# Fetching the chosen experts' factors by register address, and a new place for the router and the low-rank products

### What does this kernel compute?

```python
pooled = hidden_states.mean(axis=1)
h = relu(pooled @ gw1.T + gb1)
top_vals, top_idx = top_k(h @ gw2.T + gb2, 2)           # E = 8 experts
gates = softmax(top_vals)
def _svd_moe(x, Wm, U, S, V, b, idx, gates):            # R = 16
    main = einsum('bsd,od->bso', x, Wm)
    Ug, Sg, Vg = U[idx], S[idx], V[idx]
    xv  = einsum('bsd,bkrd->bksr', x, Vg)
    xvs = xv * Sg[:, :, None, :]
    eo  = einsum('bksr,bkor->bkso', xvs, Ug)
    return main + einsum('bkso,bk->bso', eo, gates) + b
```

### What was edited?

SP reads the index of each chosen expert into a register and fetches that expert's V, U and S of q, k and v by address: 16 transfers per group. XV becomes 24 fp32 products: for each tensor and half of the channels, one per sample, that give 32 rows (2 experts x 16) beside each other. POOL adds the two halves of the turned input back to fp32 (XP) and spreads the gates to the 32 rows of each sample (gown). The logits G(2,1) move from block three to the end of block two, G(2,2) and the products XV to the end of block four, on PE, DVE and ACT alike. V and U of all experts for q, k, v are no longer loaded or split.

```diff
 MIXTURE_ORDER pe:
-        ("OM", -1, 1), ("TC", 0, 1), ("QK", 1, 3), ("MT", 0, 3),
-        ("AV", 0, 2), ("S", 0, 3), ("G", 2, 1), ("V", 1, 0), ("TN", 0, 2), ("OUT", 0, 1), ("M", 1, 0),
+        ("OM", -1, 1), ("TC", 0, 1), ("QK", 1, 3), ("G", 2, 1), ("MT", 0, 3),
+        ("AV", 0, 2), ("S", 0, 3), ("V", 1, 0), ("TN", 0, 2), ("OUT", 0, 1), ("M", 1, 0),
...
-        ("AV", 0, 3), ("S", 1, 0), ("G", 2, 2), ("XV", 2, 0), ("TN", 0, 3), ("OUT", 0, 2), ("M", 1, 1),
-        ("OM", -1, 3), ("TC", 0, 3), ("XV", 2, 1), ("XV", 2, 2), ("MT", 1, 1),
+        ("AV", 0, 3), ("S", 1, 0), ("TN", 0, 3), ("OUT", 0, 2), ("M", 1, 1),
+        ("OM", -1, 3), ("TC", 0, 3), ("G", 2, 2), ("XV", 2, 0), ("XV", 2, 1), ("MT", 1, 1), ("XV", 2, 2),
 MIXTURE_ORDER act:
-        ("AV", 0, 1), ("SX", 0, 2), ("QK", 1, 2), ("G", 2, 0), ("TC", 0, 1), ("QK", 1, 3),
-        ("AV", 0, 2), ("SX", 0, 3), ("V", 1, 0), ("TC", 0, 2), ("G", 2, 1), ("V", 1, 1),
+        ("AV", 0, 1), ("SX", 0, 2), ("QK", 1, 2), ("G", 2, 0), ("TC", 0, 1), ("QK", 1, 3), ("G", 2, 1),
+        ("AV", 0, 2), ("SX", 0, 3), ("V", 1, 0), ("TC", 0, 2), ("V", 1, 1),
 MIXTURE_ORDER dve:
-        ("MX", 0, 3),
-        ("SX", 0, 3), ("G", 2, 1), ("TN", 0, 2), ...
+        ("G", 2, 1), ("MX", 0, 3),
+        ("SX", 0, 3), ("TN", 0, 2), ...
-        ("SX", 1, 0), ("G", 2, 2), ("XV", 2, 0), ("TN", 0, 3), ("OUT", 0, 2), ("M", 1, 1), ("OM", -1, 3),
-        ("TC", 0, 3), ("XV", 2, 1), ("XV", 2, 2), ("MX", 1, 1),
+        ("SX", 1, 0), ("TN", 0, 3), ("OUT", 0, 2), ("M", 1, 1), ("OM", -1, 3),
+        ("TC", 0, 3), ("G", 2, 2), ("XV", 2, 0), ("XV", 2, 1), ("MX", 1, 1), ("XV", 2, 2),
 MIXTURE_ORDER pool:
-        ("QM", 1, 0), ("QM", 1, 1), ("KM", 1, 0), ("KM", 1, 1), ("G", 2, 1), ("LN", 3), ("HB", 1),
+        ("QM", 1, 0), ("QM", 1, 1), ("XP", 2), ("KM", 1, 0), ("KM", 1, 1), ("G", 2, 1), ("LN", 3), ("HB", 1),
 PE, XV:
-                    for kc in range(KC):
-                        at = (slice(None), kc)
-                        products += split_products("vT_" + PROJ[n], at, g % 2, at, True)
-                    accumulate(ps[:, 0:GT], *products).then_inc(xv_filled.sem, 1)
+                        x_ready.wait(pe, g, 0)
+                        v_selected.wait(pe, g, 2 * G - 1)
+                    for kc in range(KC):
+                        for s in range(G):
+                            rows = v_sel[:, 2 * s:2 * s + 2].rearrange("p i (r c) -> p (i r) c", r=R)
+                            mm = nc.tensor.matmul(ps[2 * R * s:2 * R * (s + 1), 0:T],
+                                                  rows[:, :, n * KC + kc], x_plain[:, kc, s * T:(s + 1) * T],
+                                                  start=kc == 0, stop=kc == KC - 1, skip_group_check=True)
+                    mm.then_inc(xv_filled.sem, 1)
 DVE, G:
+                        u_selected.wait(dve, g, 2 * G - 1)
+                        xvs_ready.wait(dve, g - 1, 2)
+                        for i in range(3):
+                            nc.vector.tensor_scalar(w_sel[:, i], ps[:, G:2 * G], u_sel[g % 2][:, 3 * D + i:3 * D + i + 1],
+                                                    None, ALU.mult).then_inc(cT_ready.sem, 1)
 POOL, new:
+                def XP(g):
+                    low_ready.wait(pool, g, KC - 1)
+                    xv_filled.wait(pool, g - 1, 2)
+                    nc.gpsimd.tensor_tensor(x_plain[:], xnT[g % 2][:].bitcast(F32), xnT_low[g % 2][:].bitcast(F32), ALU.add
+                                            ).then_inc(x_ready.sem, 1)
 SP, new:
+                def select(g):
+                    top_ready.wait(sp, g, 1)
+                    xv_filled.wait(sp, g - 1, 2)
+                    v_filled.wait(sp, g - 2, 1)
+                    for s in range(G):
+                        for i in range(2):
+                            chosen = sp.value_load(topi[s:s + 1, i:i + 1], min_val=0, max_val=E - 1)
+                            at = slice((2 * s + i) * R, (2 * s + i + 1) * R)
+                            sp.dma_start(v_sel[:, 2 * s + i], A["v_sel"][chosen]).then_inc(v_selected.sem, 16)
+                            sp.dma_start(u_sel[g % 2][at], A["u_sel"][chosen]).then_inc(u_selected.sem, 16)
```

More of the change, by code:

```diff
@@ L50 @@
 NCOLS = 22
-MIXES, RESTS = 8, 7
+MIXES, RESTS = 5, 4
+SEL = G * 2 * R
+VSEL, USEL = 3 * KC * R, 3 * D + 3
 ROWS = ("bproj", "g2", "b2", "ob")
@@ L98 @@
 LINEAR_ONLY = ("ET", "EX", "TS", "TE", "GA", "OUT")
-MIXTURE_ONLY = ("HB", "G", "XV", "M", "MT", "MX", "KM", "OV", "OM")
+MIXTURE_ONLY = ("HB", "XP", "G", "XV", "M", "MT", "MX", "KM", "OV", "OM")
 FIRST_ORDER = dict(
@@ L306, in layer_event @@
             return LayerEvent(sem(f"{name}_lin"), sem(f"{name}_mix"), per_group)
-        hid, ident, upper, lower, plain, u_w = (k[n] for n in ("hid", "ident", "upper", "lower", "plain", "uT"))
+        hid, ident, upper, lower, plain, v_sel = (k[n] for n in ("hid", "ident", "upper", "lower", "plain", "v_sel"))
         wraw, wg, xvo_high, xvo_low, gwide, cT = (
@@ L324, in network @@
         two = sb("two", [128, PCH, 2])
[L325 to L328, removed]
+        with ExitStack() as first:
+            wsum, ybias, yt, *z = (first.enter_context(nc.sbuf_tensor(name, [128, D], F32))
+                                   for name in ("wsum", "ybias", "yt", "z0", "z1"))
+        x_plain = sb("x_plain", [128, KC, GT])
+        w_sel = sb("w_sel", [128, 3, G])
+        gown = sb("gown", [G, G, 2, R])
+        sb("z_rest", [128, 5 * D - KC * GT - 3 * G - SEL])
+        u_sel = [sb(f"u_sel{p}", [SEL, USEL]) for p in range(2)]
         pstat = sb("pstat", [128, BLOCKS, 2, 6])
@@ L443, in network @@
         h1_ready, lg_filled = mixture_event("h1_ready"), mixture_event("lg_filled")
-        top_ready, gate = mixture_event("top_ready", 2), mixture_event("gate", 9)
+        top_ready, gate = mixture_event("top_ready", 2), mixture_event("gate", 10)
         gexp_ready = mixture_event("gexp_ready")
@@ L454, in network @@
         mpart = mixture_event("mpart", 2 * G)
+        v_selected, u_selected = mixture_event("v_selected", 2 * G, 16), mixture_event("u_selected", 2 * G, 16)
+        x_ready = mixture_event("x_ready")
         w_loaded, cols_loaded, rows_loaded = sem("w_loaded"), sem("cols_loaded"), sem("rows_loaded")
@@ L562, in QK @@
                             pe.wait_ge(lin_lower, 3)
+                        if g == NG:
+                            pe.wait_ge(w_lower, 3)
                     cols = slice(cc * 128, (cc + 1) * 128)
@@ L570, in QK @@
                             xvs_ready.wait(pe, g, tensor)
-                        products.append((u_w[name][:, cols], xvs[tensor][:]))
+                        products.append((u_sel[g % 2][:, tensor * D + cc * 128:tensor * D + (cc + 1) * 128], xvs[tensor][:]))
                     accumulate(ps[:, 0:GT], *products).then_inc(qk_filled.sem, 1)
@@ L585, in V @@
                         if mix:
-                            products.append((xvs[2][:, cols], u_w["v"][:]))
+                            products.append((xvs[2][:, cols], u_sel[g % 2][:, 2 * D:3 * D]))
                         mm = accumulate(ps[0:T, i * D:(i + 1) * D], *products)
@@ L645, in G_ @@
                         ps = next_a(("G", g, n, 0), cT_ready, g, 3)
-                        gate.wait(pe, g, 8)
-                        nc.tensor.transpose(ps[:, 0:G], gwide[:].rearrange("p e r -> p (e r)"), ident[0:G, 0:G]
+                        gate.wait(pe, g, 9)
+                        nc.tensor.transpose(ps[:, 0:G], gwide[:].rearrange("p e r -> p (e r)"), ident[0:G, 0:G])
+                        nc.tensor.transpose(ps[:, G:2 * G], gown[:].rearrange("p s k r -> p (s k r)"), ident[0:G, 0:G]
                                             ).then_inc(gt_filled.sem, 1)
@@ L651, in XV @@
                     ps = next_a(("XV", g, n, 0), xvs_ready, g, n)
[L652 to L655, removed]
                     if n == 0:
-                        low_ready.wait(pe, g, KC - 1)
-                    products = []
+                        x_ready.wait(pe, g, 0)
+                        v_selected.wait(pe, g, 2 * G - 1)
                     for kc in range(KC):
-                        at = (slice(None), kc)
-                        products += split_products("vT_" + PROJ[n], at, g % 2, at, True)
-                    accumulate(ps[:, 0:GT], *products).then_inc(xv_filled.sem, 1)
+                        for s in range(G):
[4 more added lines that the diff above has]
+                    mm.then_inc(xv_filled.sem, 1)
                 def AV(g, s):
@@ L907, in store_last_image, with rest_landed @@
                         act.dma_start(out[b, first:last], hid[TXT + first:TXT + last, b]).then_inc(stored, 16)
-                def split_vT():
-                    split("vT_", "qkv")
+                def rest_landed():
                     act.wait_ge(rest_loaded, 16 * RESTS)
@@ L929, in _ @@
                 run("act", dict(XT=XT, QK=QK, V=V, SX=SX, G=G_, AV=AV, TC=TC, LNX=LNX, TE=TE, ET=ET, EX=EX,
```

(57 more changed lines are left out.)

### What did one profiled run look like?

How to read it: one execution, slowest core, us unless ns; L and a number is a source line. 1 busy time by engine, 2 the same in 40 slices (tenths; PEclk the granted TensorE clock), 3 DMA queues, 4 the chain that set the end, 5 groups by cost and what they waited for, 6 DMA issues and landing times.

```text
span 598.9 us, 14579 instructions
## 1 busy us (share of the span) xinstructions
PE 560.8 (94%) x6022; PEld 439.4 (73%) x6022; DVE 418.8 (70%) x1045; ACT 259.2 (43%) x511; POOL 242.7 (41%) x278
## 2 busy tenths in 40 slices
PE   6778989999999999999999999999999999999797
PEld 3566767877887877677677787787787877787576
DVE  7778898888797777558566667576475666574664
ACT  2354436355454553332644444535436335424342
POOL 5375437233170533255352542543433425516000
PEclk9799999999999999999999999999999999999999
DMA  8340622000000000000000001001010010010012
GB/s 310 99 156 2 199 90 73 1 10 11 1 11 2 1 2 1 2 1 1 3 2 1 2 2 32 1 3 32 2 33 1 1 34 1 1 32 2 2 33 63
DMA packets 10605, 18.81 MB, mean 31 GB/s; under 512 B 1902, under 2 KB 7966, under 8 KB 10541
## 3 DMA queue, kind: packets, MB, share of 16 engines
q1 hardware_dynamic: 9819, 17.80, 8.8%
q0 software_dynamic: 672, 0.05, 0.3%
q10 hardware_dynamic: 50, 0.04, 0.0%
HBM read 12.94 MB, written 3.74 MB: 28 GB/s over the span
## 4 chain that ended last, share of the span: by engine, by line
PE 79%; DVE 11%; ACT 3%; POOL 3%; DMA 2%; issue 2%; DVEq 0%; POOLq 0%; ACTq 0%
PE psA L540 35%; PE psS L596 14%; PE psO L675 9%; PE psO L540 8%; PE psN L686 4%; DVE probs L965 3%; PE psN L696 2%; DVE mtop L973 2%; PE psS L614 2%; PE psA L550 2%; POOL gath L1293 2%; DMA gath<-in_coeff,idx 1%; PE psA L630 1%; ACT q_full L820 1%; DMA hid<-z 1%
## 5 line engine op out<-in xcount | busy, mean ns | idle before, releaser
L1252 POOL TENSOR_SCALAR q_half<-q_full,parity 128x456 f32<-128x456 f32 x62 | 89.2, 1450 | 102.5 <-ACT q_full L820 90.2
L965 DVE TENSOR_TENSOR probs<-psS,mask 114x912 f32<-114x912 f32 x64 | 67.8, 1100 | 15.7 <-PE psS L596 15.6
L973 DVE TENSOR_REDUCE mtop<-psS 114x8 f32<-114x912 f32 x64 | 67.9, 1102 | 10.9 <-PE psS L596 10.7
L840 ACT ACTIVATE probs<-psS 114x912 f32<-114x912 f32 x64 | 56.1, 929 | 21.1 <-PE psS L596 21.1
L596 PE MATMUL psS<-q_half,k_full 32*114 32x228 f32 x1024 | 63.5, 362 | 0.8 <-POOL q_half L1252 0.8
L675 PE MATMUL psO<-probs,v_ext 114*32 114x114 f32 x2048 | 63.2, 264 | 0.0
L1252 POOL TENSOR_SCALAR k_half<-k_full,parity 128x456 f32<-128x456 f32 x32 | 45.3, 1427 | 41.2 <-ACT k_full L820 41.2
L854 ACT ACTIVATE avT<-psO 128x456 f32<-128x456 f32 x64 | 35.3, 551 | 55.1 <-PE psO L675 55.1
L675 PEld LDWEIGHTS psO<-probs,v_ext 114*32 114x32 f32 x2048 | 47.5, 109 | 13.3 <-issue 8.0
L596 PEld LDWEIGHTS psS<-q_half,k_full 32*114 32x114 f32 x1024 | 45.5, 172 | 7.5 <-issue 6.4
L1244 POOL TENSOR_TENSOR rstd<-ve,nhalf 114x4 f32<-114x4 f32 x16 | 16.7, 1045 | 81.4 <-DVE mneg L952 71.3
(11 more groups left out here) (258 smaller groups left out, 1397.0 us busy)
## 6 DMA issues: line engine op xcount, KB each, us to landing
xin<-in_xin SPq DMA_DIRECT2D x9, 896.0 KB, 6.0
out<-hid SPq DMA_DIRECT2D x7, 308.0 KB
hid<-z SPq DMA_DIRECT2D x9, 128.0 KB, 2.6
out<-hid SPq DMA_DIRECT2D x7, 144.0 KB
wraw<-in_w_proj SPq DMA_DIRECT2D x2, 384.0 KB, 3.6
rows<-in_rows SPq DMA_DIRECT2D x1, 512.0 KB, 5.9
gath<-in_coeff,idx POOLq DMA_INDIRECT x20, 3.5
out<-hid SPq DMA_DIRECT2D x4, 77.0 KB
```

Of the source, the lines that this page charges most:

```text
L840: nc.scalar.activation(of_pair(probs[s % 2], p), pair(p), ACT.Exp).then_inc(probs_ready.of(g).sem, 1)
L965: nc.vector.tensor_tensor(of_pair(probs[s % 2], p), pair(p), mask[:].unsqueeze(1).unsqueeze(1).broadcast_to([T, 2, SLOTS, T]), ALU.mult).t ...
L973: nc.vector.tensor_reduce(mtop[s][:, 2 * p:2 * p + 2], pair(p), AX.X, ALU.max).then_inc(max_done.sem, 1)
L1252: ins = nc.gpsimd.tensor_scalar(half[tensor][g % 2][:, cc, par], full[tensor][g % 2][:, cc], parity[:, par:par + 1], None, ALU.mult)
```

### How long did it take before?

| | before |
|---|---|
| time, median of 3 (range) | 600.54 us (600.19 to 601.07) |
| profiled execution, its time and span | 601.32 us, 598.9 us |
| granted PE clock, mean | 0.992 |
| busy: PE, DVE, ACT, POOL | 560.8, 418.8, 259.2, 242.7 us |
| chain that ended last: PE, DVE, ACT | 79%, 11%, 3% |
| four scalings of the gates on DVE, at 398.34 us | 0.60 us |
| one DMA issue after another on SP, at 63.87 to 65.76 us | 0.47 us apart |

### Did it help?

New time over old: 1.0548, so slower.

| | before | after |
|---|---|---|
| time, median (range) | 600.48 us (600.19 to 601.07) | 634.06 us (630.29 to 636.77) |
| ratio, 95% interval | | 1.0548 (1.0515 to 1.0581): slower |
| profiled span | 598.9 us | 630.2 us |
| granted PE clock, mean | 0.992 | 0.965 |
| PE busy, PE not busy (span less busy) | 560.8, 38.1 us | 560.1, 70.1 us |

PE has nearly the same busy time as before although its products became smaller, and 32 us more of not being busy. The page after: PE's busy tenths and the granted clock in 40 slices.

What follows compares the result with a forecast made beforehand. In the mixture layers the in-order PE sets the pace. +3.0 us in each of seven groups, with 1 or 2 us perhaps given back in the eighth: 600.5 + 21 - 1.5 = 620 us, range 604 to 640.

Steps and rivals of the forecast that it cites:

- The saved products: Per group, 24 new low-rank products take 0.75 us where 18 took 3.8 us, relieving PE of about 3.0 us.
- the case for the other side: Banks and ACT wait far less than suggested, so 3.0 us stay saved in eight groups: 576 us; faster 0.10.
- Block four: Removed q products' time becomes waiting; at its end, two banks in turn behind late DVE lose PE 1.35 us.
- Blocks two and three: In block two, ACT's gate exponential waits for POOL's two 2.83 us halves; the next products start about 1.7 us later.
- The fetch: 16 issues of 0.47 us and a landing have some 18 us: no wait, unless register loads exceed 1 us.

### Why was the prediction right in its direction, and where its steps missed?

The main cause of the loss is the new place of the router and the low-rank products in the engines' lists, above all at the end of block four (a group has four blocks, one per sample), where the products take two banks in turn and PE waits for DVE to read them. With the three products in one bank, and the row-max transpose behind them, the kernel took 614.0 us, against 634.1 with the whole change and 600.5 before; part of that gain is the clock, which then falls in fewer groups. The fetch in every group is not the main part: without it the kernel took 623.7 us, and the old kernel with only the new order, and no fetch, took 633.6 us. That this last time meets 634.1 us is partly chance: that kernel kept the larger old products, 1.85 us in each block four, but had no late fetch and little of the slower clock that cost the changed kernel some 11 us. The prediction said slower, 620 us with a range of 604 to 640. The time lies in the range, 14 us above the point; that it does is owed to the width of the range and not to the sum, which lacked two costs, the late first fetch and the slower clock. Its steps:

- **The saved products.** It took the 24 new products for three quarters of 32 that last 0.99 us and got 0.75 us, a saving of 3.0 us per group. Those 32 are records in the trace, and an fp32 product stands as two of them (384 in eight groups, 48 for 24 products), so the term was mis-sized twofold: 1.41 us measured, a saving of 2.4 us. It enters the forecast only in the case for the other side (576 us). Between the old products and the new ones in the new order, both at the full clock, a steady block four differs by 1.85 us (12.77 against 10.92).
- **Block four.** It said that the removed products had covered a wait of M (the logits for the row maxima) for ACT's exponentials, and that this part would become waiting. That was right: M waits 1.35 us and starts 4.09 us into the block, as before. It said that two banks in turn behind a late DVE would then hold PE up by 1.35 us. That was right too, and the block is 1.56 us longer at the full clock; but it put the holds at the fourth and fifth use of the banks, and the longest, 1.74 us, came at the third, the second low-rank product, whose bank held the turned gates. The fifth use, the third product, waited 0.34 us. With the three products in one bank the block is as short as before (9.34 us).
- **Blocks two and three.** It said that ACT's gate exponential would wait for POOL behind two halves of 2.83 us and push M by 1.7 us. The way was right: ACT waits 3.35 us there, the chain that ended last runs from POOL's halves over that exponential and ACT's next ones to M, and M comes 1.2 us later. The size was off, as the steps from the end of POOL's halves to M took 2.8 us and not 3.2. PE shows only 0.3 us of this as a wait of M. The rest, 0.95 us, it has spent in block two, on the logits and on the transpose behind them, which now takes a bank whose k eviction it must wait for (0.60 us). The prediction did not name that wait; it lies beside the chain, and what it would cost alone was not tried.
- **The fetch.** It allowed 16 issues of 0.47 us and 18 us of time, and no wait unless register loads took over 1 us; the first group it expected to give back 1 or 2 us. Of the five steady groups none waited. But SP took some 0.8 us per issue with the register steps between them, although a register load itself took only 0.28 us, and the first group, fetched while the last linear group but one runs, whose blocks last some 6.8 us, had only some 10 us; PE waited 4.5 us. Its block four grew by 3.6 us; with the experts fetched once ahead it was 1.6 us shorter than before, and the kernel took 623.7 us.
- **The clock.** It was missing. At the waits of block four PE's clock falls to 1.2 GHz for a few us in six of the seven later groups; with these waits mostly filled by repeated products, and nothing else gained, the kernel took 623.0 us instead of 634.1. So about 11 us, a third of the loss, is PE's clock. The Trainium skill's page "TensorE: Matmul & The Clock Gate" (Part 1: The HAM clock gate) says that the throttled clock is the default and that activity releases it; the trace agrees: 1.00 before the waits, 0.50 behind them, and no fall where the waits are filled. In the seventh of these groups the same waits left the clock at 1.00.

By blocks the later AVs (the product that opens each block) of the two traces drift apart by 32 us, which add up so: some 16.5 us are waits and moved work in the later groups at full clock (2.6 us in each of five, 1.3 and 2.2 us in the two before), 3.3 us the first group, and the remaining 12 us the slower clock. Against this the prediction's 620 us had the stalls too large by some 4.5 us (21 us), counted a gain of 1.5 us for the first group instead of the loss of 3.3 us, and lacked the clock.

Where the gain of the smaller products went is shown too: with one bank, the logits back in block three and eight fixed experts fetched once ahead (so with other experts' outputs), the kernel took 599.3 us, the same as before within the interval. The loss is undone, and still the 2.4 us per group that PE saves turn into waits of 1.4 us for ACT's exponentials and 1.0 us for DVE in block four. What a list would gain in which other work fills these 2.4 us was not tried.

### What carries over to other kernels?

Work on a busy in-order engine may be what covers another engine's delay: before making it smaller, look at which wait ended last just before it and just after it, and at the banks that its neighbours take in turn. A step moved to win time for a transfer moves every buffer turn behind it; try the move alone, on the old work, first. A short wait in the view can also be the rest of a long chain: what PE had lost just before it may hide the cost, and the chain that ended last shows it. And price an idle stretch of PE twice, once for itself and once for the clock behind it, where the granted clock shows a fall.

### What did the runs show of the hardware?

- Behind waits of 1.35 and 1.74 us within some 6 us the granted clock fell from 1.00 to 0.50, and the 32 records of AV took 1.65 us instead of 0.99. Repeating a product with the same result in these waits kept it at 1.00 and made the kernel 11 us faster, with 440 more matmul records. The fall is not certain: at 468 us, behind the same waits, the clock stayed at 1.00, and so it did in iterations 9 to 13 of the old kernel in the new order, behind waits of 1.4, 0.9 and 0.6 us.
- A pair of fetches by register address took SP some 1.6 us (issues of 0.33 to 0.36 us in the first group, with a register load and its steps between pairs); from issue to landing it took 1.8 to 1.9 us in the median for 48 KB. The register load itself was short:

```profile
L1443 SPq TENSOR_LOAD <-topi x64: 272/277/475, 232.0 to 550.7; - x64
```
